# GpSimd forms the attention result's low half behind the low halves of the rotated pieces

### What is the reference?

```python
def attention(x):
    q, k, v = (x @ dequant(codes, scales) for codes, scales in qkv)   # (codes - 8) * scale
    q, k = rope(q), rope(k)                  # per head of 128
    k, v = repeat(k, 4), repeat(v, 4)
    attn = softmax(q @ k.T / sqrt(128) + causal_mask)
    return (attn @ v) @ dequant(o_codes, o_scales)

x = x + layernorm(attention(layernorm(x)))
x = x + layernorm(feed_forward(layernorm(x)))    # silu(gate) * up, then down
```

### What does the change do?

In each slot of GpSimd's list `o_low(n - 2)`, the low half of the attention result of head n-2, moves from ahead of the slot's `rope_low` calls to behind them; it still comes ahead of `rope_add`. The `rope_low` calls of slot h are those of the pieces made two slots before: Q2 in slot 0, Q3 in slot 1, K and Q0 in slot 2, Q1 in slot 3. The first two slots of the first unit, which have no `o_low`, are as they were, and the last two slots of the last unit have no `rope_low`.

```diff
@@ -595,10 +595,10 @@
                         if h == 1:
                             rope_low(0, 0, "Q3")
                     else:
-                        o_low(n - 2)
                         for V, vpar, piece, bank, taken in made_two_before(U, r, h, slots):
                             if piece != "V":
                                 rope_low(V, vpar, piece)
+                        o_low(n - 2)
                     if first and h == 0:
                         start_rope("Q3")
                     else:
```

### What did one profiled run look like?

How to read it: one execution, slowest core, us unless ns; L and a number is a source line. 1 busy time by engine, 2 the same in 40 slices (tenths; PEclk the granted TensorE clock), 3 DMA queues, 4 the chain that set the end, 5 groups by cost and what they waited for, 6 DMA issues and landing times.

```text
span 1478.0 us, 33061 instructions
## 1 busy us (share of the span) xinstructions
PE 1386.7 (94%) x10944; PEld 837.3 (57%) x10944; DVE 1115.5 (75%) x2480; ACT 987.1 (67%) x2582; POOL 996.5 (67%) x710
## 2 busy tenths in 40 slices
PE   3689999999999999999999999999999968999998
PEld 1455665656656666666666665666666643454543
DVE  7856787777777878777777877788878795686744
ACT  2468777777777878877877887778777853241321
POOL 2369888888878888888888888888888751010100
PEclk9899999999999999999999999999999988999999
DMA  7389999999998998998899989899999854011000
GB/s 231 80 171 173 172 173 179 171 189 178 186 171 180 170 177 171 171 174 165 166 167 180 173 171 172 172 169 187 175 165 179 154 104 81 16 43 51 8 30 29
DMA packets 523323, 217.09 MB, mean 147 GB/s; under 512 B 479280, under 2 KB 481424, under 8 KB 523152
## 3 DMA queue, kind: packets, MB, share of 16 engines
q1 hardware_dynamic: 520592, 210.74, 72.9%
q0 software_dynamic: 2560, 4.23, 1.7%
HBM read 55.44 MB, written 4.29 MB: 40 GB/s over the span
## 4 chain that ended last, share of the span: by engine, by line
PE 63%; SPq 10%; DMA 9%; issue 6%; POOL 4%; DVE 4%; ACT 3%; POOLq 0%; DVEq 0%; ACTq 0%
DMA ot<-o_parts 7%; PE ps_p L848 6%; PE ps_p L849 6%; PE ps_p L873 5%; PE ps_p L874 5%; PE ps_p L851 5%; PE ps_s L1083 4%; PE ps_s L1082 4%; SPq L419 4%; PE ps_s L888 3%; PE ps_s L886 3%; PE ps_s L887 3%; PE ps_o L904 3%; PE ps_o L902 3%; PE ps_o L903 3%
## 5 line engine op out<-in xcount | busy, mean ns | idle before, releaser
L546 POOL TENSOR_TENSOR p_lo<-prob,p_hi 128x1280 f16<-128x1280 f32 x128 | 335.9, 2624 | 113.2 <-ACT p_hi L695 91.6
L1208 DVE SCALAR_TENSOR_TENSOR y<-ps_p,wo_scale,y 128x512 f32<-128x512 f32 x512 | 380.5, 744 | 32.8 <-PE ps_p L874 32.2
L686 ACT ACTIVATE prob<-prob,exp_bias 128x512 f32<-128x512 f32 (+3 forms) x512 | 285.5, 558 | 12.4
L1221 DVE CUSTOM_DVE_ANT_0 prob<-ps_s,mask 128x512 f32<-128x512 f32 (+3 forms) x512 | 236.7, 482 | 39.0 <-PE ps_s L888 38.6
L848 PE MATMUL ps_p<-x_hi,w_hi 128*128 128x512 f16 x640 | 244.5, 382 | 5.5 <-DVE w_lo L1108 3.9
L849 PE MATMUL ps_p<-x_lo,w_hi 128*128 128x512 f16 x640 | 244.4, 382 | 0.0
L873 PE MATMUL ps_p<-ot,wo 128*128 128x512 f16 x512 | 197.6, 386 | 36.7 <-DMA ot<-o_parts 27.6
L902 PE MATMUL ps_o<-v_hi,ffn_w 128*128 128x128 f16 x1280 | 221.8, 219 | 0.0
L903 PE MATMUL ps_o<-v_lo,ffn_w 128*128 128x128 f16 x1280 | 221.8, 219 | 0.0
L904 PE MATMUL ps_o<-v_hi,ffn_w 128*128 128x128 f16 x1280 | 221.7, 219 | 0.0
L530 POOL TENSOR_TENSOR rot<-rot,swap 128x512 f32<-128x512 f32 x160 | 202.6, 1275 | 24.8 <-DMA swap<-other 24.7
(11 more groups left out here) (113 smaller groups left out, 2945.7 us busy)
## 6 DMA issues: line engine op xcount, KB each, us to landing
swap<-other SPq DMA_DIRECT2D x320, 128.0 KB, 2.8
w_code<-w_codes SPq DMA_DIRECT2D x36, 384.0 KB, 3.5
w_scale<-scratch SPq DMA_DIRECT2D x36, 384.0 KB, 5.2
o_code<-o_codes SPq DMA_DIRECT2D x35, 256.0 KB, 3.1
swap<-x SPq DMA_DIRECT2D x16, 256.0 KB, 2.8
out<-z SPq DMA_DIRECT2D x16, 256.0 KB, 2.0
ffn_w<-x SPq DMA_DIRECT2D x3, 1024.0 KB, 9.5
ffn_w<-p_hi SPq DMA_TRANSPOSE x128, 3.7
```

The costliest lines, as they stand in the source:

```text
L546: pool.tensor_tensor(p_lo[:, :], prob[:, hp, :], p_hi[:, :], ALU.subtract).then_inc(p_lod, 1)
L686: act.activation(prob[:, hp, a:a + w], prob[:, hp, a:a + w], ACT.Exp, bias=exp_bias[:, hp, i:i + 1], scale=-1.0, accum_out=exp_sum[:, hp, ...
L1208: dve.scalar_tensor_tensor(tile, ps_p[:, bank, :], scale, tile, ALU.mult, ALU.add).then_inc(o_add, 1)
L1221: dve.tensor_tensor_reduce(prob[:, hp, P_AT[i]:P_AT[i] + w], ps_s[:, bank, col:col + w], mask[:, S - w:], -SCORE_SCALE, NO_MINIMUM, ALU.ad ...
```

### What were the times without the change?

| | us |
|---|---|
| median of 3 runs | 1477.96 |
| lowest and highest | 1477.52, 1479.47 |
| the profiled execution's own time | 1479.83 |
| its span in the profile | 1478.0 |

### What was predicted before the run?

TensorE was taken to bound the stage. Slot 2 costs 28 us, the one-piece slots some 4 us, absorbed waits take back 8 us: 24 us net on 1477.96 us, so 1502 us predicted, range 1480 to 1525 us.

### Faster or slower?

The edit cost 0.62% of the run time.

The changed kernel took 1485.34 us in the median (1484.47 to 1493.40, 5 runs) against 1477.96 us before: 7.4 us slower. The ratio over all the runs, which is not the quotient of the two medians, is 1.0062 with a 95% interval of 1.0034 to 1.0090. A second series gave 1488.75 us against 1479.44 us (8 and 27 runs), 1.0068 with 1.0043 to 1.0093. It also varies more: all its times lie between 1483.0 and 1497.3 us, those of the kernel before between 1476.2 and 1484.5 us. The first profile is of an execution of 1493.40 us, the second of one of 1482.98 us, so what only the first shows is more than the median's loss.

What follows compares the result with a forecast made beforehand.

Steps and rivals of the forecast that it cites:

- TensorE bounds the stage: Attention stage: TensorE busy for 94% of the span, its waits on the turned result only 15.3 us in a thousand.
- what is late is lost: TensorE in the attention stage: little is left to win, and whatever reaches it late costs time.
- The delay of slot 2: Slot 2 of each unit: two low halves go ahead of the result's, so its turn goes out 1.85 us later.
- the term of 28 us: Slot 2: TensorE loses 0.9 us on average in each of 31 units, waiting for the late result.
- The 4 us that it put on the other slots: Slots with one low half ahead: 0.2 us of delay at the turned result, mostly within slack, some 4 us together.
- a gain that the forecast saw: GpSimd's waits for ScalarE's high half, 48 cases, 38.2 us together, filled by the other low half, hiding delay in one-piece slots.
- 3.2 us for the landing: Slot 2: the turn lands 3.2 us after issue, at 744.15, while TensorE wants it at 743.63: 0.5 us lost.
- The rival forecast: GpSimd's idle time filled, pieces sooner, half of TensorE's waits on the result vanish, slack takes the delay: 1472 us; faster 0.11.

### Why was the prediction right in its direction and wrong in its size and its cause?

**The claim that TensorE bounds the stage was right, with little to win there.** It is busy for 98.6% of the stretch from 400 to 1150 us before and 98.9% after, and the best of the variants, with slot 2 left as it was, gained 0.13% with an interval that reaches past zero (0.9972 to 1.0002). That what is late is lost was wrong. The forecast had the direction right, but not for its reason: what it charged came to nothing net in the steady units, and a cost that it did not have made the kernel slower. In this the direction was luck.

**The delay of slot 2 was forecast right as a delay and wrong as a cost, and this is the step that failed.** In slot 2 of each unit of the attention stage two other low halves now go ahead of the result's. The forecast put out by 1.85 us the turn there, that is the issue of the transposing DMA that brings the result to TensorE; it went out 1.82 us later after the low half of the probabilities. It then charged 0.9 us of lost TensorE time in each of 31 units, 28 us, a mean that it assumed from one slot with 0.5 us. With slot 2 changed alone the kernel was 14 us slower, half of that: TensorE's idle time at the tile behind it rose from 0.25 to 0.81 us a unit. In the full change it fell to 0.18 us: the term of 28 us is nothing in the steady units, which became 0.27 us shorter each. The 4 us that it put on the other slots did not come either: their idle time at the same tile fell from 0.19 to 0.03 us a unit.

**What paid for it was a gain that the forecast saw but did not follow.** It knew that GpSimd waited for ScalarE ahead of the result's low half (38.2 us in the steady thousand) and counted on the other low half to fill that wait, but only as a cover for the delay of the same slot. In slot 1, GpSimd's fullest, filling the wait shortens the list itself: 11.13 us became 10.26. The next slot's low half of the probabilities, which follows without a gap, begins 0.9 us earlier against TensorE, and with it all of slot 2, so 1.8 us of delay became 0.9: the turn was issued 4.1 us before TensorE was free for the tile with the old order, and 3.2 us with the new (means over the units 10 to 29). A second thing took most of the rest, and the forecast did not have it. It counted 3.2 us for the landing, the median over all slots, but in slot 2 the turns took 3.85 us in the mean with the old order and 3.19 us with the new. In the three kernels with the old order in slot 2 this mean was 3.79 to 3.85 us, in the seven profiles with the late turn 3.09 to 3.29 us; why the later turn lands sooner is open. With both the result landed 0.3 us later against TensorE, and not 1.8. With slot 2 changed alone the turn was issued 2.4 us before TensorE was free and landed after 3.09 us, and TensorE had to wait for it in each of the 20 units. The rival forecast, that the filled waits would cover the delay and give a little more, was the better account of the steady units. With only units 10 and up in the new order the kernel took 1478.2 us against 1478.6: no loss, and no gain clear of the noise.

**The main cause of the measured loss was not in the forecast: the order matters in the first ten units, and mostly through GpSimd's loads of the gate and up weights.** In the units 2 to 9 GpSimd issues such a load behind its slot 3, the last of the unit. Before, it did so 1.5 to 2.2 us behind the issue of the result's turn. Now the lead is 1.1 us or less, and in some units under 0.4 us. Two things take it away together: in slot 3 itself the result's low half stands with no other low half between it and the load (with slots 0, 1 and 3 changed the lead was 0.6 to 1.1 us), and after the late turn of slot 2 SyncE's queue comes later to the turn of slot 3 (with slot 2 alone changed the lead was 1.2 to 2.2 us); only both at once brought it below 0.4. At the first of these loads it was 2.19 us before, 1.19 us with slot 2 changed alone, 1.07 us with the other three changed, and 0.12 us with all four. Where the lead was under 0.4 us the turn landed after 6.8 to 8.4 us instead of 3.1, TensorE stood for up to 4.7 us, and time was lost that the unit didn't win back; in the slower profile the slots with such landings lost 3.9 and 5.3 of the 12.9 us that the units 2 to 9 lost, in the faster one there was one, and 3.5 us were lost in these units. How many such landings an execution has may also explain the spread of the times, 1483 to 1497 us where the kernel before kept to 1476 to 1485; two profiles, with two and one, are too few to show it. With the loads moved behind the last unit the two orders took 1481.85 and 1481.60 us: the loss of 7 to 9 us is gone. So the loads are necessary for it. That they act by meeting the turn rests on the landings: in three profiles (two of the changed kernel, one with the old order kept in the units 0 and 1) all five turns with a lead under 0.4 us took 6.8 us or more, and no other turn ahead of these loads did. It does not hang on the new order: in all ten profiles, old order or new, the last turn of the stage is issued within 0.15 us of a load by GpSimd and landed after 7.7 to 8.9 us. An attempt to hold the load back by a wait removed the long landings but cost GpSimd as much (1494.9 us), so it proves nothing for the collision.

The traces agree here with the Trainium skill, page "DMA: Bandwidth & Descriptors", section "Issuing engines are not separate DMA queues": DMAs issued by the scalar, sync or gpsimd engine run on the same 16 engines and interleave. The turn comes from SyncE and the load from GpSimd, and the turn's 3.1 us became 6.8 to 8.4 us.

**The clock made some of the stalls dearer.** With the stall of 3.5 us that ended at 263 us the granted clock was 0.66 in the mean of ten microseconds, that is at the lower of its two levels (1.2 GHz instead of 2.4) for 6.8 us; with the one that ended at 187 us it fell for 3.4 us. In the kernel before it stayed at the higher level from 100 to 1150 us. I estimate the cost of the two falls, half of their length, at 3.4 and 1.7 us, inside the 5.3 and 3.9 us above. The second profile bears this out: its stall of 3.38 us at 185 us, nearly the same as the 3.44 us at 187 us, was followed by no fall, and its slot cost 2.3 us and not 3.9. The page "TensorE: Matmul & The Clock Gate" of the Trainium skill, section "What's actually happening", says that the array's clock follows how busy TensorE has been lately; the trace agrees in that both falls come with a long idle time, though the stall at 185 us shows that as long an idle time can pass without one.

**The first two units hold another part.** The pipeline has no slack there: the first result has to land before the first output projection. In the timeline of the kernel before that tile waits 0.60 us:

```profile
96.05 0.58 PE L873 MATMUL ps_p<-ot,wo 128*128 128x512 f16 x1 [0.60 <-issue]
```

In the timeline of the kernel after it waits 3.48 us (the profile names no releaser, but the turn landed at 95.96 us before and at 97.53 us after):

```profile
97.62 0.59 PE L873 MATMUL ps_p<-ot,wo 128*128 128x512 f16 x1 [3.48 <-issue]
```

Its turn was issued at 92.84 us before and at 94.48 us after, and the tile began 1.6 us later; the scores ahead of it had come 1.3 us sooner (93.32 instead of 94.63 us), which is lost in that wait. A second one follows: the tile at 121.12 us waited 3.53 us for the turned result, where before it waited 1.76 us (at 118.32 us). The clock was at the lower level for 3.4 us from 96.0 us before, and after for 6.8 us from 94.7 us and 3.4 us from 122.0 us. With the old order kept in the units 0 and 1 alone the loss fell from 0.68% to 0.30%, and with the old order up to unit 9 to nothing. The intervals of these runs are about 0.2% wide on either side, so the split between the first two units and the eight behind them is half and half only roughly. At unit 2 the profiles of the changed kernel are 1.9 and 4.0 us behind; that the rest of this part comes from how the units behind it then fall against the loads is argued, not shown. What the two profiles lose behind the start of the last unit, 1.5 and 3.4 us, stays open.

### What carries over to other kernels?

The cost of a delay in a loop cannot be read off until the rest of the loop is moved too: follow an idle time that is filled through the fullest part of the engine's list to what starts behind it, and set it off against the delay. Take the landing time of the transfer in question, slot by slot, and not the median of all of its kind: here 3.85 us against 3.2. Look at the stretches that are unlike the steady one: here 22 of 32 units gained, and the other ten, with extra loads and no slack, decided the time. When an order on one engine changes, list the DMAs that it issues itself and how long behind a critical transfer of another queue each starts; where the lead shrank from 2 us to under 0.4, the landing more than doubled.

### What did the runs show of the hardware?

- A transposing DMA of 128 x 1024 float16 values landed in 3.1 to 3.2 us in the median, and in up to 5.4 us in the units 10 to 29, where GpSimd issues no load. With a load of 128 x 1376 values started within 0.4 us of it, it took 6.8 to 8.4 us (5 of 5); with the load 0.6 to 1.2 us behind it, 3.1 to 5.4 us; with the load 1.5 us or more behind it, 3.1 to 4.4 us.
- GpSimd's subtraction of 128 x 512 values takes 1.16 us, and up to 1.88 us where it overlaps 0.8 to 0.9 us of VectorE's `w_lo` (2.3 to 3.4 us long there). The work that stands there pays: `o_low` had a mean of 1261 ns before and 1165 after, `rope_low` on q 1169 and 1301 ns.
